# A fused recurrent layer with eight routed experts on one core: last output tile in column halves, a weight load moved, two pieces of ScalarE work reordered

## What was changed

The last of the eight output tiles is computed as two products of 128 columns in two banks, and multiplied, added and stored in two halves. The load of expert 1's second weights stands behind the load of the first decays in SyncE's program, where it stood in front of the turning of expert 1's slots. On ScalarE the bias rows of expert 3 move from the loop's pass 2 to pass 3, and the first square_g stands behind the silus in pass 2, where it stood ahead of them.

```diff
--- before.py
+++ after.py
@@ -316,6 +316,7 @@
         WARM_UP = 16
         TRANSPOSED, FC1_BANKS, CB_BANK, Y_BANKS = 0, [1, 2, 3, 4], 5, [6, 7]
         S_BANKS = [[TRANSPOSED, TRANSPOSED], [TRANSPOSED, TRANSPOSED], [3, 4], Y_BANKS]
+        LAST_BANKS = [Y_BANKS[1], FC1_BANKS[0]]
         NB1 = len(FC1_BANKS)
         FIRST_SUMS = bank[3][:, TILES * NSMALL:TILES * NSMALL + 3]
         ROW_SUMS = bank[CB_BANK][:, SEQ + P:SEQ + P + TILES]
@@ -392,7 +393,6 @@
             sp.dma_start(wout[:, :, :], w_out_t.rearrange("(h p) d -> p h d", p=P)).then_inc(wout_loaded, 16)
             sp.wait_ge(w1_split, 1)
             load_w1(2)
-            load_w2(1)
             sp.wait_ge(decay_t_ready, 1)
             sp.dma_start(decay_dram, decay_t[:, :]).then_inc(decay_stored, 16)
             turn_slots(1)
@@ -401,6 +401,7 @@
             load_w1(3)
             sp.wait_ge(decay_stored, 16)
             load_decays(0)
+            load_w2(1)
             for e in range(E):
                 if e == 0:
                     turn_slots(2)
@@ -437,10 +438,12 @@
                 else:
                     sp.wait_ge(out_ready, 1)
                 sp.dma_start(out_v[:, t, :], moe[:, t, :]).then_inc(stored, 16)
-            for c in range(2):
-                sp.wait_ge(out_ready, c + 2)
-                sp.dma_start(out_v[:, 6 + c:7 + c, :], moe[:, 6 + c:7 + c, :]).then_inc(stored, 16)
-            sp.wait_ge(stored, 80)
+            sp.wait_ge(out_ready, 2)
+            sp.dma_start(out_v[:, 6:7, :], moe[:, 6:7, :]).then_inc(stored, 16)
+            for i in range(2):
+                sp.wait_ge(out_ready, i + 3)
+                sp.dma_start(out_v[:, 7:8, i * P:(i + 1) * P], moe[:, 7:8, i * P:(i + 1) * P]).then_inc(stored, 16)
+            sp.wait_ge(stored, 96)
 
         @block.gpsimd
         def _(pool):
@@ -713,13 +716,15 @@
                     square_w1(e + 3)
                 if e + 2 in SPLIT:
                     square_w2(e + 2)
-                if 2 <= e and e + 1 < E:
+                if e == 3:
+                    bias_rows(3)
+                if 3 <= e and e + 1 < E:
                     bias_rows(e + 1)
                 if e == 2:
-                    square_g(0)
                     for j in range(5, NX):
                         conv_silu(j)
                     A.activation(nothing[:, 1:2], nothing[:, 0:1], ACT.Gelu)
+                    square_g(0)
                 if e in (3, 5):
                     square_g(e // 2)
             copy_x(SEQS - 1)
@@ -1097,6 +1102,14 @@
                 rows = s_out[:, t, :] if i == 0 else out_rows(i, t % 2)
                 V.scalar_tensor_tensor(moe[:, t, :], rows, rms[:, 1, t:t + 1], moe_s[:, t, :],
                                        ALU.mult, ALU.mult).then_inc(product_ready, 1)
+
+            def last_half(i):
+                t, cols = TILES - 1, slice(i * P, (i + 1) * P)
+                dve.wait_ge(s_psum, t + 1 + i)
+                V.scalar_tensor_tensor(moe[:, t, cols], bank[LAST_BANKS[i]][:, 0:P], rms[:, 1, t:t + 1],
+                                       moe_s[:, t, cols], ALU.mult, ALU.mult).then_inc(product_ready, 1)
+                dve.wait_ge(product_ready, t + 1 + i)
+                V.tensor_tensor(moe[:, t, cols], moe[:, t, cols], x_again[:, t, cols], ALU.add).then_inc(out_ready, 1)
 
             def add_x(first, end):
                 dve.wait_ge(product_ready, end)
@@ -1166,9 +1179,10 @@
             for t in range(6):
                 multiply(t)
             add_x(4, 6)
-            for t in (6, 7):
-                multiply(t)
-                add_x(t, t + 1)
+            multiply(6)
+            add_x(6, 7)
+            for i in range(2):
+                last_half(i)
 
         @block.tensor
         def _(pe):
@@ -1377,6 +1391,19 @@
                     tokens = slice(c * P, (c + 1) * P)
                     for h in range(HT):
                         last = T.matmul(out_rows(b, c), gs[b][:, h, tokens], wout[:, h, :],
+                                        start=(h == 0), stop=(h == HT - 1))
+                    last.then_inc(s_psum, 1)
+
+            def last_out():
+                b = SEQS - 1
+                pe.wait_ge(g_ready, 2 * b + 2)
+                pe.wait_ge(eo_ready, E * CH)
+                for h in range(HT):
+                    last = T.matmul(out_rows(b, 0), gs[b][:, h, 0:P], wout[:, h, :], start=(h == 0), stop=(h == HT - 1))
+                last.then_inc(s_psum, 1)
+                for i in range(2):
+                    for h in range(HT):
+                        last = T.matmul(bank[LAST_BANKS[i]][:, 0:P], gs[b][:, h, P:SEQ], wout[:, h, i * P:(i + 1) * P],
                                         start=(h == 0), stop=(h == HT - 1))
                     last.then_inc(s_psum, 1)
 
@@ -1446,7 +1473,7 @@
             out_proj(1)
             row_sums(SEQS - 1)
             out_proj(2)
-            out_proj(SEQS - 1)
+            last_out()
 
 
 def kernel(**inputs):
```

## The computation

```python
x = L0_attn_u                                   # 4 x 256 x 256, f32
xn = layernorm(x)
# s: a state-space layer (d_inner 512, 4 heads, state 64, chunks of 32)
z, xBC, dt = split(xn @ W_in.T)
xBC = silu(causal_conv4(xBC) + b_conv)          # gives xh, B, C
y = ssd(xh * dt, A * dt, B, C) + xh * D
g = y * silu(z)
s = (g * rsqrt(mean(g * g) + EPS) * norm_w) @ W_out.T
# g2: 8 experts, top 2, capacity 256 rows each
h  = gelu(disp @ fc1_w + fc1_b)                 # 256 -> 1024
eo = h @ fc2_w + fc2_b                          # 1024 -> 256
ffn = sum over the two choices of gate * eo[idx, pos]
out = x + s * silu(ffn)
```

## Baseline

| what | value |
|---|---|
| time, median of 3 | 185.32 us (184.01 to 185.51) |
| the profiled execution | 185.82 us, span 184.1 us |
| granted TensorE clock, mean | 0.988 |
| busy share: PE, DVE, ACT, POOL | 94%, 73%, 72%, 32% |
| chain that ended last: PE, DMA, DVE, ACT | 47%, 17%, 12%, 9% |
| DMA rate in the slice from 36.8 to 41.4 us | 361 GB/s |
| mixing products, from the first of two passes to the next product | 0.44 us at 256 columns (108.68 to 109.12), 0.22 us at 128 (108.46 to 108.68) |

### One profiled run, no edit

How to read it: one execution, slowest core, us unless ns; L and a number is a source line. 1 busy time by engine, 2 the same in 40 slices (tenths; PEclk the granted TensorE clock), 3 DMA queues, 4 the chain that set the end, 5 groups by cost and what they waited for, 6 DMA issues and landing times.

```text
span 184.1 us, 3180 instructions
## 1 busy us (share of the span) xinstructions
PE 172.5 (94%) x1113; PEld 139.0 (76%) x1113; DVE 134.2 (73%) x324; ACT 132.3 (72%) x221; POOL 59.7 (32%) x70
## 2 busy tenths in 40 slices
PE   6799989995999999999999799999999999999992
PEld 6667454682767768878888698898899888899781
DVE  0774999899608999291898039399985889896685
ACT  2358799986498679999978999479799468071150
POOL 7296006810401282024028105330091150246040
PEclk9999999999699999999999999999999999999998
DMA  5899995596699859689979982799693190052446
GB/s 149 287 417 406 372 145 160 217 361 135 143 321 150 303 84 283 155 264 334 182 175 260 303 100 59 246 263 87 153 298 42 24 260 0 2 56 32 103 162 222
DMA packets 34896, 35.50 MB, mean 193 GB/s; under 512 B 14040, under 2 KB 30912, under 8 KB 34880
## 3 DMA queue, kind: packets, MB, share of 16 engines
q1 hardware_dynamic: 30944, 30.83, 60.9%
q0 software_dynamic: 3072, 4.14, 16.6%
q10 hardware_dynamic: 864, 0.33, 0.7%
HBM read 26.94 MB, written 5.26 MB: 175 GB/s over the span
## 4 chain that ended last, share of the span: by engine, by line
PE 47%; DMA 17%; DVE 12%; ACT 9%; issue 8%; POOL 3%; SPq 1%; ACTq 0%; POOLq 0%; DVEq 0%
PE bank L1336 17%; PE bank L1311 15%; DMA moe_rows<-eo,row_i 8%; DMA slots<-xn_rows,gather_i 4%; PE bank L1215 4%; PE bank L1332 3%; DMA x_sb<-x 2%; DMA w<-moe_rows 2%; PE bank L1366 2%; POOL slots L487 2%; PE bank L1186 2%; DVE hid L886 2%; DMA slots_t<-slots 1%; DVE mix L1028 1%; ACT xc L604 1%
## 5 line engine op out<-in xcount | busy, mean ns | idle before, releaser
L1311 PE MATMUL bank<-slots_t,w1s 128*128 128x256 f16 x384 | 46.1, 278 | 3.9 <-DMA slots_t<-slots 2.2
L1311 PEld LDWEIGHTS bank<-slots_t,w1s 128*128 128x128 f16 x384 | 37.9, 101 | 11.0 <-DMA slots_t<-slots 2.7
L508 POOL DMA_INDIRECT moe_rows<-eo,row_i x16 | 27.3, 1703 | 54.7 <-DVE eo L1073 52.2
L635 ACT ACTIVATE hid<-bank,b,fc_back 128x256 f32<-128x256 f32 x64 | 34.3, 581 | 13.6 <-PE bank L1311 11.0
L1336 PE MATMUL bank<-w,hid 128*128 128x256 f32 x192 | 43.1, 380 | 0.0
L1336 PEld LDWEIGHTS bank<-w,hid 128*128 128x128 f32 x192 | 35.9, 190 | 4.8
L487 POOL DMA_INDIRECT slots<-xn_rows,gather_i x16 | 17.9, 1121 | 48.4 <-DMA slots_t<-slots 38.3
L977 DVE SCALAR_TENSOR_TENSOR w1s<-w,to_half,w1s 128x2048 f16<-128x2048 f32 x8 | 18.8, 2344 | 9.1 <-ACT w1s L570 9.1
L992 DVE SCALAR_TENSOR_TENSOR conv<-bank,taps,conv 128x510 f32<-128x510 f32 (+2 forms) x30 | 21.8, 744 | 0.9 <-ACT conv L597 0.2
L570 ACT ACTIVATE w1s<-w,to_half 128x2048 f16<-128x2048 f32 x8 | 16.1, 2008 | 0.6 <-DVEq L937 0.6
L551 ACT ACTIVATE w1s<-w 128x2048 f16<-128x2048 f32 x8 | 15.2, 1896 | 0.0
(11 more groups left out here) (203 smaller groups left out, 261.2 us busy)
## 6 DMA issues: line engine op xcount, KB each, us to landing
w<-fc_w SPq DMA_DIRECT2D x16, 1024.0 KB, 9.2
decays<-decay_rows SPq DMA_DIRECT2D x4, 512.0 KB, 6.2
x_sb<-x SPq DMA_DIRECT2D x2, 512.0 KB, 5.7
moe_rows<-eo SPq DMA_DIRECT2D x2, 512.0 KB, 12.3
b<-fc_b SPq DMA_DIRECT2D x8, 128.0 KB, 9.7
xn_rows<-xh SPq DMA_DIRECT2D x2, 512.0 KB, 8.4
w<-x SPq DMA_DIRECT2D x1, 1024.0 KB, 5.7
w<-moe_rows SPq DMA_DIRECT2D x4, 256.0 KB, 3.3
```

The source lines that it names most:

```text
L508: G.indirect_dma_start(out=moe_dram, out_offset=bass.IndirectOffsetOnAxis(ap=row_i[:, h, e:e + 1].bitcast(U32), axis=0), in_=eo[:, u, h, : ...
L635: A.activation(hid[:, e % 2, f, :], bank[FC1_BANKS[f % NB1]][:, 0:CAP], ACT.Gelu, bias=b1[:, e, f:f + 1], scale=fc1_back[:, e + 1:e + 2]). ...
L1311: last = T.matmul(dst, w1s[:, e % 2, a, k, f * P:(f + 1) * P], slots_t[:, e % 2, b, k, :], start=(k == 0 and (a, b) == PRODUCTS[0]), stop= ...
```

## A guess before measuring

TensorE was taken to carry the chain nearly to the end; load -1.9, ScalarE -1.1 and tail +0.4 us sum to -2.6. Allowing for lost gains, 2.2 off 185.3 gave 183.1 us, range 181.8 to 185.2.

## Timing with the edit

New time over old: 0.9858, so faster.

| | before | changed | ratio, 95% interval |
|---|---|---|---|
| first comparison, medians | 185.02 us | 182.27 us (182.0 to 182.54) | 0.9858 [0.9811, 0.9905] |
| repeated, medians | 184.12 us | 181.94 us (181.68 to 182.82) | 0.9896 [0.9866, 0.9926] |
| profiled execution, span | 184.1 us | 180.8 us | |
| chain: PE, DMA, DVE, ACT | 47%, 17%, 12%, 9% | 60%, 11%, 13%, 4% | |

What follows compares the result with a forecast made beforehand.

Steps and rivals of the forecast that it cites:

- the moved load: TensorE's 2.22 us wait before 45.46 for expert 1's transposed slots: gather lands some 2 us sooner, most goes, -1.9 us.
- ScalarE's order: Fc1 of expert 4: TensorE's 1.20 us wait goes as about 3 us leaves the front of the silus, -1.1 us.
- the bias rows still come in time: Expert 3 on ScalarE: bias rows, now behind two squares, should be done before its second product ends at 118.
- The tail: Last output tile: VectorE's half operations and a third store issued behind 181.09 cost +0.4 us; TensorE's halves cost no more.
- TensorE's part: Last tile: two passes of 128 columns cost 0.22 us, two of 256 columns 0.44, so halves cost no more.
- VectorE's part: Last tile, from 180.98: four half operations in place of 0.48 and 0.42 us add an estimated 0.2 us.
- The rival that weight loads bind the half products: Last tile's 16 passes cost 3.5 us, not 1.8, and a scatter swallows early gains: 187.2 us; slower given 0.08.
- The expected loss of early gains in later waits for weights or scatters: After the early gains: some may be lost in waits for scatters or weights, so 2.2 us counted of 2.6.

## Afterwards

### Why the prediction was right, and which of its terms were off

The forecast was 183.1 us from 185.3, a gain of 2.2; measured were 182.27 from 185.02, a gain of 2.75, and 181.94 from 184.12, one of 2.2, when repeated.

**The main cause is the moved load.** With the load of expert 1's second weights put behind the first decays and nothing else changed, the kernel took 182.42 us against 184.59, a ratio of 0.9863 [0.9815, 0.9911]; the whole change gave 0.9858 and, repeated, 0.9896. Compared at a granted clock of 0.996 and above alone, the load is worth 2.05 us and the whole change 2.2. The forecast put 1.9 us on this part, and the mechanism is the one that it named: the 1 MB load shared the DMA queues with the gather of expert 1's rows. From 35.0 to 43.0 us the queues' share was 0.95 at 337 GB/s before and 0.61 at 212 GB/s after, a difference of 1.0 MB; the gather's last step in the chain shortened from 7.59 to 6.06 us, and TensorE's wait for the turned slots from 2.22 to 0.60 us. It is so in all eight profiles: that step took 7.54 to 7.60 us in the four kernels with the load in its old place, and 6.06, 5.92, 5.88 and about 4.6 us in the four with it moved. The Trainium skill, DMA: Bandwidth & Descriptors, section "Issuing engines are not separate DMA queues", says that DMAs of SyncE and GpSimd run on the same 16 engines and interleave; the trace agrees, with 1.5 us that a GpSimd gather loses to a SyncE load in these two profiles.

The size was put together from the wrong pieces, which happened to balance; that the sum came out is in part luck. The forecast took the gather to land 2 us sooner, from the time that 1 MB takes at 361 GB/s. It landed 1.5 us sooner in the changed kernel, and in the last microsecond before that, 39.0 to 40.0 us, the queues moved 21 GB/s at a share of 0.09: the queues were nearly empty then, and what held the last rows stays open. A part of the gain went into a wait that the sum did not have, 0.91 us for the second half of the turned rows at 50.29. Against that, the profiled execution of before lost about 1.55 us to a half clock behind the wait (the 12 and the 36 passes of fc1 took 1.83 and 5.30 us; after, 1.48 and 4.09), which the forecast did not take from those rows. The base of 185.3 us contains such executions; at the full clock the kernel before takes 184.06 us. A wait of this length does not always bring that loss: the kernel with ScalarE's order alone had the wait too, 2.18 us, and ran the 36 passes in 4.09 us.

**ScalarE's order was sized from one execution.** The forecast took 1.1 us from the 1.20 us that TensorE waited in fc1 of expert 4. Alone, the order gave 0.5 us by the medians, a ratio of 0.9946 [0.9912, 0.9979], and 0.9 us between executions at a clock of 0.996 and above. The cause of the wait is as forecast, the scatter of expert 1 that the bias rows wait for. But it varies: in the five profiles with the old order TensorE waited 1.20, 0.69, 0.46, 0.33 and 0.00 us there, and in the three with the new one 0.00. The new order takes away a wait that came in four of the five, and was longest in the trace from which it was sized. With the load moved, putting the old order back gave 182.47 us against 181.94, with overlapping intervals of the ratios, so its share in the whole change is not settled. The forecast that the bias rows still come in time was right: they ended at 112.66, and expert 3's second product after 114.

**The tail was forecast too dear.** It was put at +0.4 us; alone it measured 184.52 us against 184.59, a ratio of 1.0009 [0.9969, 1.0049]. In the profiles the last stretch, from the second sequence's output projection on, is 14.92 us before and 15.22 in the changed kernel; over the eight profiles it is 14.88 to 15.15 with the whole tile and 15.02 to 15.26 with the halves, some 0.2 us more in the mean, so the sign may be right. TensorE's part was right: 16 passes of 128 columns took 1.95 us and eight of 256 columns 1.89. VectorE's part was put too low: it took 1.26 us from the start to the end of the last tile, in place of 0.94 (180.98 to 181.92), 0.3 us more and not 0.2. Two things outweighed most of that. The third store's issue cost nothing at the end: the last issue ended 0.36 us after VectorE's last operation, before 0.37. And the sum left out the end of the last store, now half the size: the span ends 1.98 us after VectorE's last operation (1.95 to 1.99 in four profiles), before 2.18 (2.12 to 2.18 in four).

**The rival that weight loads bind the half products** (16 passes at 3.5 us instead of 1.8) is refuted by the 1.95 us. The expected loss of early gains in later waits for weights or scatters was hardly seen. Two profiles at the full clock, both with the new order on ScalarE, differ up to the tail by the load alone: where it was moved, TensorE began the projection behind expert 1's fc1 at 49.64 against 51.15, and the output projection of the second sequence at 164.94 against 166.45, 1.5 us earlier at both places. With the load alone moved, the profiles show 4.1 us at the first place (48.41 against 52.50) and 4.6 at the second (164.57 against 169.18), but that sets an execution of 181.34 us, where the median is 182.42, against one of 185.82, where it is 184.59, with the clock's part included. The moved load is in time: it is issued at 49.11, and TensorE comes to expert 1's second products at 69.29 without a wait. What stays open is why the parts give more than the whole: at the full clock the load alone gave 2.05 us and the order alone 0.9, and all three parts together 2.2.

### What to carry to other kernels

A load that nobody needed for more than 30 us cost 2 us here, because a short gather on the critical path was under way; look in the stretch of a DMA wait for what else is in the queues, and move what can wait behind it. A wait on a DMA or a scatter in one trace is one draw: before its length goes into a sum, ask how it varies, or count only a part of it. Where the granted clock differs between executions of one program, compare executions at the same clock as well. And splitting the last tile pays only if what it takes off the last operation and store exceeds the extra instructions; here it did not.

### What the runs showed of the hardware that was not expected

The granted clock falls to one half for 2 to 4 us in some executions of one program and not in others, at places that differ: at 46 to 50 us in one profile of the kernel before, at about 12 to 15 us in those of two kernels that differ from it (in the last tile alone, and by products that fill TensorE's wait), nowhere in the five others. Behind the wait it cost 1.2 us on the 36 passes of fc1, as much as a part of the change. The Trainium skill, TensorE: Matmul & The Clock Gate, section "What's actually happening", says that an idle engine's clock is halved until activity releases it; here the fall at 46 us came after a wait of 2.22 us, but waits of 2.14 and 2.18 us at the same place brought none, so what decides it is open here.

VectorE's addition of 512 columns at 175.52 took 1.27 us, and 0.69 us when the same kernel was profiled again. The difference is GpSimd, whose two additions ran from 173.74 to 176.24 in the one:

```profile
173.74 2.50 POOL L525 TENSOR_TENSOR w<-w 128x512 f32<-128x512 f32 x2 [7.02 <-DVE w L1103]
```

and from 173.07 to 175.57 in the other, where VectorE's began at 175.49. The Trainium skill, SBUF — State Buffer, section "SBUF: two separate sides", says that a VectorE operation with two inputs in SBUF and a GpSimd operation that reads SBUF take a shared pair of ports one at a time, and that the later one is blocked. The trace agrees: in the six of eight profiles in which VectorE's addition began well before GpSimd's end it took 0.90 to 1.27 us and ended 0.54 or 0.55 us after GpSimd's; in the two others it took 0.69 us.
